# Deformable 3x3 convolution: regions turned once in the prologue, and the convolution of four images in one set of matmuls with block-diagonal weights

## The diff under test

The regions are no longer turned in the loop of pairs. In the prologue each normalized chunk of eight rows is also cut into 17 strips by GpSimd (`cut_strips`), turned by nine transposes (`transposes`), copied out by ScalarE (`turned`) and stored in DRAM with its pixels on rows (`xw_d`). In the loop, four transfers of 256 KB load the regions of a pair straight into `XT` (`load_regions`).

The order of the taps in `VS` becomes kx, ky, with the pixels of a tap side by side, which the matmuls into `pV` bring about by the order in which they write. The convolution then reads `VS` in place: nine matmuls, one for each tap, with a 128 x 128 weight that has the same 32 x 32 block for each image on its diagonal. The twelve copies into `v2` are gone. The mixes of the second group stand between the transposes of the first in TensorE's order.

```diff
@@ -47,18 +47,19 @@
...
 XCH = 512
 NXC = HW // XCH
 RPC = XCH // W
 LOADS = 8
 XHR = 8
+STRIPS = PADC // TILE_C
+EVEN = (STRIPS + 1) // 2
+ODD = STRIPS // 2
 
 
 def v_count(act, gi):
...
@@ -118,8 +120,8 @@
         mixb_s = sb("mixb_s", [P, 1])
         wom = sb("wom", [KS * C, KS, C])
         bom_s = sb("bom_s", [OMG, 1])
-        wc = sb("wc", [KS * C, KS, C])
-        v2 = sb("v2", [KS * C, IPG, KS, PX])
+        wc = sb("wc", [P, TAPS, P])
+        strips = sb("strips", [P, 2, STRIPS, XHR * TILE_C])
         bias_s = sb("bias_s", [P, 1])
         perm_s = sb("perm_s", [P, P])
...
@@ -135,10 +137,9 @@
         bt = sb("bt", [2 * MODES, 2, 2, P])
         xx = sb("xx", [P, 2, 2, H])
         wm = sb("wm", [P, 2, P])
-        strips = sb("strips", [P, PADC // TILE_C, REG_R, TILE_C])
+        xs = sb("xs", [P, 2, EVEN * P])
         zero = sb("zero", [P, TOP * PADC])
-        win = sb("win", [P, 2, REG_R, PADC])
-        stg = win
+        stg = sb("stg", [P, 2, XHR, PADC])
         x1r = sb("x1r", [P, 2, PX])
         outs = sb("outs", [P, 2, PX])
...
@@ -305,8 +307,8 @@
 
             tiles = VGROUPS[gi]
             n = len(tiles)
-            dst = VS[q].rearrange("p (k t n) -> p t k n", k=KS, t=NT)[:, tiles[0]:tiles[0] + n]
-            return dst, pV[gi % 2][:, 0:n * TAPC].rearrange("p (t k n) -> p t k n", t=n, k=KS)
+            dst = VS[q].rearrange("p (k t n) -> p t k n", k=TAPS, t=NT)[:, tiles[0]:tiles[0] + n]
+            return dst, pV[gi % 2][:, 0:n * TAPC].rearrange("p (t k n) -> p t k n", t=n, k=TAPS)
 
         def expanded(q, r, h):
 
...
@@ -370,19 +375,16 @@
                         sp.dma_start(xh_d[g * P:(g + 1) * P,
                                           bass.ds(j * (2 * XHR * PADC) + (TOP + q * XHR) * PADC, XHR * PADC)],
                                      stg[:, q, :, :].rearrange("p a b -> p (a b)")).then_inc(xh_st[q], 16)
-            sp.wait_ge(pad_st, 16 * 2 * g_count)
+                        sp.wait_ge(xs_done, j * 2 + (g * N_XH + q + 1))
+                        rows = xw_d[bass.ds(j * (2 * XHR * TILE_C) + (g * PADR + TOP + q * XHR) * TILE_C,
+                                            XHR * TILE_C), :]
+                        sp.dma_start(rows[:, 0:ODD * P], xs[XHR * TILE_C:P, q, 0:ODD * P]).then_inc(xw_st[q], 16)
+                        sp.dma_start(rows[:, ODD * P:], xs[0:XHR * TILE_C, q, :]).then_inc(xw_st[q], 16)
+            sp.wait_ge(pad_st, 16 * 4 * g_count)
             sp.wait_ge(x1_st, 16 * LOADS * g_count)
             for q in range(2):
                 sp.wait_ge(xh_st[q], 16 * (N_XH // 2) * g_count)
-
...
 
+            def load_regions(n, q, place):
+
+                g, local = place(n)
+                wait(sp, v_done, (n - 1) * len(VGROUPS))
+                rows = xw_d[bass.ds((local * TILE_R + g * PADR) * TILE_C, REG_R * TILE_C), :]
+                left, right = XT[q][0:REG_R * TILE_C, :], XT[q][REG_R * TILE_C:P, :]
+                sp.dma_start(left[:, 0:ODD * P], rows[:, ODD * P:2 * ODD * P]).then_inc(xt_ld[q], 16)
+                sp.dma_start(left[:, ODD * P:], rows[:, 0:ODD * P]).then_inc(xt_ld[q], 16)
+                sp.dma_start(right[:, 0:ODD * P], rows[:, 0:ODD * P]).then_inc(xt_ld[q], 16)
+                sp.dma_start(right[:, ODD * P:], rows[:, EVEN * P:]).then_inc(xt_ld[q], 16)
+
             def step(N, q, on, place):
                 if isinstance(N, int) and N == -1:
                     load_rows(0, 0, place)
                 if not isinstance(N, int) or N + 2 < PAIRS:
                     load_rows(N + 2, q, place)
-                if on[-1]:
...
-                if on[2]:
-                    sp.wait_ge(v_act, (N - 1) * VN[1])
-                    sp.wait_ge(v_dve, (N - 1) * VN[0])
-                    wait(sp, conv_done, N - 2)
-                    for b in range(IPG):
-                        for ky in range(KS):
-                            sp.dma_start(v2[ky * C:(ky + 1) * C, b, :, :].rearrange("c k n -> c (k n)"),
-                                         VS[q][b * C:(b + 1) * C, ky * KS * PX:(ky + 1) * KS * PX]) \
-                                .then_inc(v2_ld, 16)
             steps(sp, step)
             for q in range(2):
                 sp.wait_ge(out_st[q], 16 * (NPAIR // 2) * g_count)
...
+            def cut_strips(g, j, q):
+
+                pool.wait_ge(xh_done, j * 2 + (g * N_XH + q + 1))
+                if not (isinstance(j, int) and j == 0 and g == 0):
+                    pool.wait_ge(xs_T, j * 2 + (g * N_XH + q - 1))
+                pool.nop(nofuse=True)
+                nc.gpsimd.tensor_copy(strips[:, q, :, :].rearrange("p s (r x) -> p r s x", r=XHR),
+                                      stg[:, q, :, :].rearrange("p r (s x) -> p r s x", x=TILE_C)) \
+                    .then_inc(strips_done, 1)
+
+            for g in range(g_count):
+                if g == 0:
+                    for q in range(2):
+                        cut_strips(g, 0, q)
...
@@ -492,13 +514,6 @@
                         pool.nop(nofuse=True)
                         nc.gpsimd.tensor_tensor(half[:, rn % 2, :, 0:SQ, 1], prod[:, rn % 2, :, :],
                                                 half[:, rn % 2, :, 0:SQ, 0], ALU.subtract).then_inc(low_done, 1)
-                    if on[1] and r == 0:
-                        n = N - 1
-                        pool.wait_ge(win_ld[1 - q], (n - (1 - q)) * 8 + 16)
-                        wait(pool, t_done, n * 4)
-                        pool.nop(nofuse=True)
-                        nc.gpsimd.tensor_copy(strips[:, :, :, :].rearrange("p s r x -> p r s x"),
-                                              win[:, 1 - q, :, :].rearrange("p r (s x) -> p r s x", x=TILE_C))                             .then_inc(strips_done, 1)
                     if on[0] and r == HATS_AT:
                         pool.wait_ge(lin_done, N + 1)
...
 
+            def turned(g, j, q):
+
+                act.wait_ge(xs_T, j * 2 + (g * N_XH + q + 1))
+                for k in range(EVEN // 4):
+                    nc.scalar.activation(xs[:, q, k * 512:(k + 1) * 512], pT[q][k][:, :], ACT.Copy)
+                nc.scalar.activation(xs[0:XHR * TILE_C, q, ODD * P:], pT[q][2][0:XHR * TILE_C, 0:P],
+                                     ACT.Copy).then_inc(xs_done, 1)
+
             for g in range(g_count):
                 deviation(g, 1)
...
                         normalize(g, 0, q)
+                    for q in range(2):
+                        turned(g, 0, q)
                     first = 1
                 with act.Fori(first, N_XH // 2) as j:
                     for q in range(2):
                         act.wait_ge(xh_st[q], (j + g * (N_XH // 2)) * 16)
+                        act.wait_ge(strips_done, j * 2 + (g * N_XH + q - 1))
                         normalize(g, j, q)
+                    for q in range(2):
+                        act.wait_ge(xw_st[q], (j + g * (N_XH // 2)) * 32)
+                        turned(g, j, q)
             act.wait_ge(x1_st, 16 * LOADS * g_count)
             act.wait_ge(blocks_ld, 16 * NBLOCK)
...
@@ -604,15 +633,8 @@
                     if on[2] and V_ACT[r]:
                         act.wait_ge(v_done, (N - 2) * len(VGROUPS) + (r + 1))
                         if v_count(1, r) == 0:
-                            wait(act, v2_ld, (N - 3) * (16 * NV2))
+                            wait(act, conv_done, N - 3)
                         nc.scalar.activation(*evacuate(q, r), ACT.Copy).then_inc(v_act, 1)
-                    if on[1] and r in T_AT:
-                        k = T_AT.index(r)
-                        act.wait_ge(t_done, (N - 1) * 4 + (k + 1))
-                        if k == 0:
-                            wait(act, v_done, (N - 3) * len(VGROUPS) + len(VGROUPS))
-                        nc.scalar.activation(XT[1 - q][:, k * 512:(k + 1) * 512], pR[:, :],
-                                             ACT.Copy).then_inc(xt_done, 1)
             steps(act, step)
 
...
@@ -935,16 +957,39 @@
             def mix(g, j, q):
                 mm(pD[q][:, :], wm[:, g, :], X[g][:, bass.ds(j * (2 * XCH) + q * XCH, XCH)],
                    start=True, stop=True).then_inc(mix_done, 1)
-            for g in range(g_count):
-                first = 0
+            def transposes(g, j, q):
+
+                pe.wait_ge(strips_done, j * 2 + (g * N_XH + q + 1))
+                if not (isinstance(j, int) and j == 0 and g == 0):
+                    pe.wait_ge(xs_done, j * 2 + (g * N_XH + q - 1))
+                for t in range(EVEN):
+                    pair = strips[:, q, 2 * t:min(2 * t + 2, STRIPS), :].rearrange("p s n -> p (s n)")
+                    rows = P if 2 * t + 1 < STRIPS else XHR * TILE_C
+                    last = nc.tensor.transpose(pT[q][t // 4][0:rows, t % 4 * P:(t % 4 + 1) * P], pair, ident[:, :])
+                last.then_inc(xs_T, 1)
+
+            MIXES = NXC // N_XH
+            for q in range(2):
+                mix(0, 0, q)
+            with pe.Fori(1, NXC // 2) as j:
```

(91 more changed lines are left out.)

## What the kernel has to compute

```python
def _L1_conv_ref(x, w_om, b_om, weight, bias):
    om = conv3x3(x, w_om) + b_om                 # 18 offsets and 9 masks for each pixel
    dy, dx, mask = ..., ..., sigmoid(om[:, 18:])
    ys = dy + ky + base_y
    xs = dx + kx + base_x
    vals = bilinear_sample(x, ys, xs) * mask     # b, c, 9 taps, h, w; zero outside the image
    out = jnp.einsum('bckhw,ock->bohw', vals, weight.reshape(Oc, -1, K2))
    return out + bias
x = x + _L0_conv_ref(_gn(x), ...)
x = x + _L1_conv_ref(_gn(x), ...)
```

## Where the time went without the edit

| | |
|---|---|
| median of 3 runs | 2178.86 us (2171.42 to 2200.46) |
| the profiled execution's own time, its span | 2152.37 us, 2150.5 us |
| PE busy (TensorE matmuls) | 1857.7 us, 86% |
| PEld busy (weight loads) | 1300.1 us, 60% |
| DVE busy (VectorE) | 1710.0 us, 80% |
| ACT busy (ScalarE) | 1630.5 us, 76% |
| POOL busy (GpSimd) | 1377.4 us, 64% |
| DMA, all queues | 363.95 MB, 60.7% of 16 engines |
| mean granted clock of TensorE | 0.963 |

### Its profile

How to read it: one execution, slowest core, us unless ns; L and a number is a source line. 1 busy time by engine, 2 the same in 40 slices (tenths; PEclk the granted TensorE clock), 3 DMA queues, 4 the chain that set the end, 5 groups by cost and what they waited for, 6 DMA issues and landing times.

```text
span 2150.5 us, 126941 instructions
## 1 busy us (share of the span) xinstructions
PE 1857.7 (86%) x50241; PEld 1300.1 (60%) x50241; DVE 1710.0 (80%) x2942; ACT 1630.5 (76%) x2854; POOL 1377.4 (64%) x1803
## 2 busy tenths in 40 slices
PE   8566259999999999999998999999999999999995
PEld 3321036666666666666665666666666666666663
DVE  8789448888888888888886888888888888888882
ACT  0003358888888888888887888888888888888882
POOL 0000047777777777777776777777777777777771
PEclk9699769999999999999999999999999999999997
DMA  9025646666666666666665666666666666666653
GB/s 347 1 98 237 268 128 158 173 173 172 173 169 172 173 173 172 170 172 173 173 173 142 158 179 173 173 172 171 170 172 173 172 171 169 173 172 173 172 155 84
DMA packets 196549, 363.95 MB, mean 169 GB/s; under 512 B 39760, under 2 KB 122480, under 8 KB 192368
## 3 DMA queue, kind: packets, MB, share of 16 engines
q1 hardware_dynamic: 196464, 362.74, 60.7%
HBM read 159.38 MB, written 52.22 MB: 98 GB/s over the span
## 4 chain that ended last, share of the span: by engine, by line
PE 45%; DVE 21%; issue 14%; SPq 5%; POOL 4%; DVEq 3%; ACT 3%; DMA 3%; ACTq 0%; POOLq 0%
PE pV L987 13%; PE pE L966 10%; DVE big L753 9%; PE pM L1012 9%; PE pM L999 7%; SPq L421 5%; PE pR L1026 3%; DVE halves L748 3%; DVE big L711 3%; DVE big L734 2%; POOL halves L493 2%; POOL prod L484 2%; DMA v<-big 2%; PE pM L1033 1%; ACT halves L588 1%
## 5 line engine op out<-in xcount | busy, mean ns | idle before, releaser
L753 DVE COPY big<-pE 128x768 f32<-128x768 f32 x768 | 725.8, 945 | 197.0 <-PE pE L966 188.2
L493 POOL TENSOR_TENSOR halves<-prod,halves 128x300 f16<-128x300 f32 x768 | 604.5, 787 | 372.8 <-DVE halves L748 259.5
L594 ACT ACTIVATE big<-pE 128x768 f32<-128x768 f32 x768 | 636.1, 828 | 95.8 <-PE pE L966 95.0
L987 PE MATMUL pV<-big 128*32 128x144 f32 x16384 | 664.8, 291 | 5.4 <-issue 2.8
L484 POOL TENSOR_TENSOR prod<-big 128x300 f32<-128x300 f32 x768 | 559.0, 728 | 73.3
L966 PEld LDWEIGHTS pE<-big,sel_s 32*128 32x128 f16 x24576 | 322.9, 92 | 327.4 <-issue 280.6
L966 PE MATMUL pE<-big,sel_s 32*128 32x64 f16 (+1 forms) x24576 | 409.4, 203 | 127.7 <-DVE big L753 108.8
L987 PEld LDWEIGHTS pV<-big 128*32 128x32 f32 x16384 | 437.2, 110 | 52.9 <-issue 8.6
L734 DVE STREAM_TRANSPOSE big<-halves 128x384 f32<-128x384 f32 x768 | 439.2, 572 | 25.9 <-POOL halves L493 4.8
L1026 PE MATMUL pR<-ident,strips 128*128 128x128 f32 x2048 | 336.4, 287 | 0.5 <-issue 0.5
L608 ACT ACTIVATE big<-pV 128x432 f32<-128x432 f32 (+1 forms) x640 | 304.9, 476 | 39.7 <-PE pV L987 16.4
(11 more groups left out here) (73 smaller groups left out, 1215.0 us busy)
## 6 DMA issues: line engine op xcount, KB each, us to landing
v<-big SPq DMA_DIRECT2D x1536, 96.0 KB
win<-xh_scratch SPq DMA_DIRECT2D x128, 544.0 KB, 3.9
big<-xh_scratch SPq DMA_DIRECT2D x384, 136.0 KB, 2.5
xh_scratch<-win SPq DMA_DIRECT2D x32, 544.0 KB, 2.7
big<-in_x SPq DMA_DIRECT2D x16, 1024.0 KB, 16.2
x_scratch<-big SPq DMA_DIRECT2D x16, 1024.0 KB, 3.9
x1r<-x_scratch SPq DMA_DIRECT2D x128, 128.0 KB, 2.1
out<-outs SPq DMA_DIRECT2D x128, 128.0 KB, 1.8
```

Of the source, the lines that this page charges most:

```text
L493: nc.gpsimd.tensor_tensor(half[:, rn % 2, :, 0:SQ, 1], prod[:, rn % 2, :, :], half[:, rn % 2, :, 0:SQ, 0], ALU.subtract).then_inc(low_done, 1)
L594: nc.scalar.activation(*expanded(1 - q, r, 0), ACT.Copy).then_inc(e_act, 1)
L753: nc.vector.tensor_copy(*expanded(1 - q, r, 1)).then_inc(e_dve, 1)
L987: last = mm(pV[r % 2][b * C:(b + 1) * C, o:o + TAPC], XT[q][:, t * P + b * C:t * P + (b + 1) * C], av[:, b * NT + t, :], start=True, stop= ...
```

## A guess before measuring

VectorE and TensorE, partners in a ring, were taken to bound a pair, with the longer convolution in front of VectorE's output addition. 2178 + 280 (pairs) + 40 (prologue) = about 2495 us, range 2400 to 2580.

## Measured

The kernel after takes 2492.48 us (median of 10 runs, 2488.55 to 2496.84), the kernel before in the same sessions 2180.33 us (2146.68 to 2206.71). The ratio is 1.15, with an interval of 1.145 to 1.155: slower by 15%. This ratio is taken over the runs of each kernel within 1.5% of its fastest, which are four of the ten of the kernel before; the two medians alone give 1.143. The profiled executions have spans of 2492.1 and 2150.5 us, 341.6 us apart, and both traces are read at these spans. They are no medians: the medians lie 312.2 us apart.

The account below looks back on a forecast made before the run.

Parts of the forecast that it names:

- the 2.9 us: Convolution in TensorE's order: new one estimated at 18 x 0.245 = 4.4 us against 1.5, all before VectorE's output addition.
- what round 1 does not give back: VectorE's 0.71 us wait for the convolution: grows by 2.9 - 0.5 = 2.4 us, rounded down to 2.2.
- only these two waits: VectorE's waits for TensorE in a pair: 0.97 us before round 2's eviction, 0.71 us for the convolution.
- only one of the four groups: Removed transposes, about 2.4 us of TensorE: only round 1's group stands before a VectorE wait, giving 0.5 us.
- The steady part: Loop of pairs, 14.1 us each before: 2.2 us more a pair, times 128 pairs, 280 us.
- The term that was mis-sized: the prologue: Prologue: strip copy, nine transposes, copies and two stores more a chunk; 40 us in all.
- which nothing covers, 40 us in all: Second group's chunks in the prologue: nothing covers their added work, 2 to 3 us a chunk, 40 us.
- The other side: Loop of pairs: TensorE's total decides, 2.9 us added and 2.4 removed nearly cancel, near 2190 us; given little (within 2%: 0.06).
- VectorE cannot pass its addition: Round 4: the output addition waits for the convolution and stands in VectorE's order before the next eviction.

## Afterwards

### Why the prediction was right, and where two of its terms were off

**The main cause.** The kernel is 15% slower because the convolution became 2.6 us longer in the one place of a pair where VectorE and TensorE take turns around it: VectorE's addition waits for the convolution, and TensorE's next expansion but one waits for the VectorE eviction behind that addition. With the new convolution alone the kernel before went from a span of 2150.5 us to 2456.5 us, 306.0 of the 341.6 us. VectorE's addition one round later brought the kernel after from 2492.1 to 2398.3 us, and with the nine taps spread over three rounds as well it took 2234.1 us, on the same matmuls. So in the kernel after it is not the amount of TensorE's work that costs, but that it stands in one block between two waits. With the new convolution put into the kernel before, where the transposes stayed in the loop, TensorE was busy 474.05 of 500 us, and amount and place were not told apart.

**Why the convolution is longer.** The prediction took the old convolution as six records in turn, four image blocks side by side, and the new one as 18 in turn at the same length: 4.4 us, 2.9 more. Before, 24 records took 1.47 us, 0.245 us for each four. After, 18 take 4.08 us, 0.227 us each. The difference is 2.6 us. The weights of one tap are 128 x 128, but only the four 32 x 32 blocks of the diagonal are not zero: a record has 32 useful rows for each image where the old one had 96. The Trainium skill, "TensorEngine Tiling (Array Packing)", section "Tiling Modes", says that the array can be run as four tiles of 32 columns that work independently and in parallel. The trace agrees: 24 records of 32 columns took 1.47 us before. In the kernel after records on the whole array, of the same 256 columns, follow each other at 0.227 us, and 24 of those would be 5.4 us. "One matmul for all images" did not save any pass of the array, as the four already ran at once.

**Which wait takes it up.** The prediction put the 2.9 us in front of VectorE's addition, whose wait was to grow by what round 1 does not give back. That wait went from 0.71 to 3.43 us in the pair that was read, and from 118.9 to 442.8 us in all. The transposes taken out of round 1 were to give back 0.5 us at VectorE's wait before its eviction of round 2, which fell by 0.43, from 0.97 to 0.54. The prediction saw only these two waits; it missed a third, before the eviction of round 1, which went from 0.42 to 0.59 us. In sum 2.72 - 0.43 + 0.17 = 2.46 us, against 2.34 us of a longer pair. The addition one round later took 93.8 us off with nothing else moved, which shows that VectorE's order behind the convolution is part of the price: its transpose and copy then run under the matmuls.

**What the removed transposes gave.** The prediction counted only one of the four groups, 0.5 us of about 2.4 us of TensorE a pair. On top of the new convolution the regions from the prologue made a pair 16.41 us instead of 16.75: 0.34 us. The mechanism held: most of TensorE's free time bought nothing. ScalarE's busy time fell by 197 us and GpSimd's by 88 us, for no gain of that size.

**The steady part, in sum.** Predicted were 2.2 us a pair and 280 us in all. A pair grew by 2.34 us (14.07 to 16.41), which over 127 pairs would be 297 us. Measured from the first addition to the last were 260.0 us. The smaller sum has its reason at the seam of the two groups and at the end. Between the groups one pair took 22.8 us before and at most 17.0 us after. The last five pairs took 74.1 us before and 64.5 after. With the new convolution alone, which also has no transfers into `v2`, the same places took at most 17.7 and 63.2 us. This term was too high by 20 us: a pair was taken a little too short, 2.2 us for 2.34, and these two places were not counted.

**The term that was mis-sized: the prologue.** Predicted were 40 us, at 2 to 3 us for each of the sixteen chunks of eight rows of the second group. The chunks did cost that: 2.59 us each, 41 us. But the first addition came 81.3 us later. About 14 us come from the first layer of the second group, whose last row was written at 252.4 us and not at 238.1, as TensorE's order now has the transposes of the first group between its mixes. About 17 us come from eight stores of 1 MB each that were now issued in one block ahead of the chunks; spread over the loop, they gave 16.5 us back. The remaining 9 us lie behind the last chunk and in the first pairs. The step that failed is "which nothing covers, 40 us in all": it priced the chunk's own work, and put at nothing what the added work delays in TensorE's order and in SyncE's, the other 40 us.

**How the total came out.** 280 and 40 were predicted, 260 and 81 measured in the traces. The two errors have opposite signs and leave 22 us, 341.6 against the 320 predicted. The median, 2492.48 us, lies 2.5 us from the 2495 forecast, because the forecast was laid on a median of 2178 us and the trace of the kernel before has a span of 2150.5; between the medians the rise is 312.2 us. That closeness is partly luck: the terms were off by 20 and 41 us, and the kernel before varies by 60 us from run to run.

**The other side.** The prediction gave little to the case in which TensorE's total work decides and the time ends near 2190 us, the work added and the work removed nearly cancelling. TensorE's busy time in a pair rose by only 0.76 us, from 13.10 to 13.86, while the pair grew by 2.34. It was right that VectorE cannot pass its addition. But the case was nearer than it seemed: with the taps spread, TensorE is busy 489.94 of 500 us, and a pair takes 14.34 us, 0.27 over the kernel before. A better order of the same matmuls comes close to that case.

**What was not foreseen in the experiments.** The regions from the prologue with the old convolution kept were expected at about 2180 us and took 2461 us; every second pair took 13.6 to 13.9 us, and the others mostly 17 to 20 us, waiting for region loads and for transfers into `v2`. Issued by ScalarE instead, the loads no longer held the samples up, but the transfers into `v2` held up the convolution, and the time was 2494 us. So loads of 1 MB a pair and twelve transfers of 96 KB a pair do not fit in beside each other at this pace: in the stretches before two such waits ended, the DMA share was 0.99 and 1.03. The new convolution pays for itself in one way: without the transfers into `v2`, no engine waits for a region load in the trace of the kernel after.

### What to carry to other kernels

Four matmuls on 32 columns each that already run side by side were not made cheaper by one with block-diagonal weights: count the records that follow each other, and the useful rows in each. Where two engines take turns, read at which of their waits a piece of work stands before giving it a price: with the transposes gone and the new convolution in, a pair was 2.3 us longer than before with the 4 us in one block and 0.3 us longer with them in three. Work moved to a prologue also delays whatever stands behind it in the order of each engine and of the queue that issues its transfers, so the timeline of those queues has to be read too.

### What the runs showed of the hardware

A transfer's place in the order of its issuer was not what decided: region loads and transfers into `v2` together reached 182 GB/s at a DMA share of 0.74 to 0.77, whether one engine or two issued them, and TensorE waited for one kind or the other. The mean share hides that the DMA engines were full in the stretches before those waits ended, at 0.99 and 1.03. The kernel before moved 172 GB/s from 500 to 1000 us at a share of 0.65.

Waits of TensorE also cost clock. In the kernel with the regions from the prologue and the old convolution, TensorE was busy 1.12 us of the four from 1006 to 1010, at a granted clock of 1.00, and from 1012 to 1016 the clock was 0.50. The 24 matmuls of the offsets, which started at 1010.16, took 2.72 us, where they take 1.49 us in the kernel after. The granted clock from 500 to 1000 us was 0.93 there and 1.00 in the kernel after. In the prologue after, with TensorE idle most of the time, the granted clock was 0.50 from 275 to 350 us, the lower of the two levels, 1.2 GHz. Eight transposes took 1.96 us there and 1.04 us at 250 us, where the clock was still high.
